# All four score chunks of a head in one visit of TensorE, with the eighth output tile between the second and third query product

## The chip, the cores and the metric

One core of one Trainium2 chip runs the kernel. The metric is device microseconds (us) of one execution. A profile is one execution taken by the hardware profiler; its span is a little shorter than its own measured time, because the time also holds what lies around the span.

Engines: PE is TensorE's matmul, PEld its weight load, DVE VectorE, ACT ScalarE, POOL GpSimd, SP SyncE (it only issues DMAs here). Each engine works through its own queue in order and waits on counters (semaphores) that other engines raise.

## The reference

Three residual blocks on `x` of 16 x 64 tokens by 512. The change lies in the first one, a cross attention:

```
queries = rope(layernorm(x) @ Wq.T)      # 32 heads of 128, in 8 groups of 4
keys    = rope(ctx @ Wk.T)               # 8 kv heads
values  = ctx @ Wv.T
attn    = softmax(causal(queries @ keys.T) / sqrt(128))
x       = x + (attn @ values) @ Wd.T
```

A self attention (32 heads of 16) and a gated low-rank feed-forward block follow; neither is touched.

## The kernel before

The keys and values of all 8 kv heads are computed first and spilled to HBM. Then the kernel goes over the kv heads g. The code of one step is `head(g, n, ...)`, written once for each engine: step 0 and step 6 are written out, steps 1 to 5 are a hardware loop, and step 7 has code of its own. Step g finishes the attention of kv head g and at the same time computes the rotated queries of head g+1. So one step has three interleaved streams, and the order in which the code lists them is the order in which each engine does them:

- **Query products.** The query projection is done in two halves p of seven products each (a Strassen-like scheme with split high and low parts: one product is six 128x512 matmuls). They accumulate in two PSUM banks, `A_BANK` (`pj[:,0]`) and `C_BANK` (`tp[:,1]`). The `stp` counter counts products. ACT copies parts aside (`part_copy` into `pc` and `u2`, counter `pcp`), DVE adds (`c_add`, counter `cadd`) and multiplies by the cosine (`t1_mul`, line 1087, counter `t1_done`), ACT swaps the halves (`swap`, lines 680 and 681, counter `swp`), POOL multiplies by the sine and adds into the query tile `qr` (lines 496 and 502, counter `rope`).
- **Attention of head g** in four chunks 0 to 3 of four batches each. PE computes scores (`scores_x`, line 1681, counter `scored`, 16 matmuls of 64 columns a chunk; the trace counts two passes of each, x64 for two chunks), DVE adds the mask and takes the maximum (`mask_max`, lines 1232 and 1234, counters `masked` and `maxed`), POOL subtracts it (line 520), ACT takes the exponential (line 805, `exped`), DVE sums and inverts (`sum_rec`, line 1247), POOL normalises (line 525, `normed`), PE transposes (line 1688 into `T_BANK`), ACT copies the transposed chunk (`p_copy`, line 809, `tp_c`), PE multiplies by the values (`pv_x`, line 1699, chunks 0 and 2 into `pv`, 1 and 3 into `sc`), ACT and DVE split the result in high and low parts.
- **Output tiles.** `out_x(g, j)`, j = 0 to 7 (line 1712, counter `outx`): 12 matmuls of 128x512 each into a bank given by `O_BANK`, added to `X` by DVE (`out_add`, line 1264, counter `x_done`). The weights `wdh`, `wdl` of these tiles are split anew in each step by ACT (`wdhi`, line 658) and DVE (`wd_split`, line 1259).

Before the change PE's step begins with the scores of chunks 0 and 1 in the banks `sc[:,0]` and `sc[:,1]`, then come the first product (`W_11`, A_BANK) and the second (`W_12`, C_BANK), the scores of chunks 2 and 3 in the same two `sc` banks once they are read out, the third product (`W_S2`, A_BANK), the transposes of chunk 0, the fourth product (`W_S1`, C_BANK), the transposes of chunk 1, the fifth product (`W_S3`, A_BANK; it needs ACT's copy `u2`), and the value products. It ends with the output tiles 4 to 7. POOL's step begins behind `w7_lo` (line 514, two instructions that split the query weights for the next step).

Of the kernel before, what the change touches and what calls it, by code (L numbers as in the profile page):

```python
# [7 lines left out]
ALU = mybir.AluOpType  # L8
ACT = mybir.ActivationFunctionType
AXX = mybir.AxisListType.X  # L10

P = 128
B, S, D = 16, 64, 512
# [48 lines left out]
def build(nc, x, ctxT, w_k, w_v, w_q, w_d, w_s, w_o, w_b, w_ag, w_eb, consts, bias_cols, bias_rows, b_thr,  # L62
          kscr, vscr, out):
    es = ExitStack()
    with es:
# [8 lines left out]
        sm4 = [sb(es, f"sm{i}", [P, 512]) for i in range(4)]  # L74
# [8 lines left out]
        mx = sb(es, "mx", [P, 4, 8])  # L83
# [119 lines left out]
        pj, sc, tp, pv = pb("pj"), pb("sc"), pb("tp"), pb("pv")  # L203
# [23 lines left out]
        stp, cadd, pcp = sem("stp"), sem("cadd"), sem("pcp")  # L227
# [34 lines left out]
            return t[:, c, :, :].rearrange("p n (a q) -> p a n q", q=S)  # L262


        N_SM = 4 * NKV
        N_SS = SCH * NSU
        XD0 = 7
# [2 lines left out]

        k_bank = [pj[:, 0, :], pj[:, 1, :], tp[:, 0, :], tp[:, 1, :]]
        A_BANK, B_BANK, C_BANK, T_BANK = pj[:, 0, :], pj[:, 1, :], tp[:, 1, :], tp[:, 0, :]
        O_BANK = [B_BANK, pv[:, 0, :], pv[:, 1, :], B_BANK, B_BANK, pv[:, 0, :], pv[:, 1, :], C_BANK]
        O6_BANK = [B_BANK, pv[:, 0, :], pv[:, 1, :], B_BANK, B_BANK, A_BANK, B_BANK, C_BANK]
        O7_BANK = [B_BANK, A_BANK, C_BANK, B_BANK, A_BANK, C_BANK, B_BANK, C_BANK]

# [16 lines left out]
        def bs(ap):  # L293
            return ap.rearrange("p (b s) -> p b s", s=S)
# [38 lines left out]
        def ri(m, k):  # L333
            return Q0 + 4 * m + k
# [321 lines left out]
        def _(act):  # L656
# [162 lines left out]
            def head(g, n, more, first=False):  # L819
                q = 4 * g  # L820

                def turn(p, k):
                    swap_q(k % 2, ri(2 * n + p, k), k, (C_BANK, cq[p], A_BANK, C_BANK)[k], 6 * n + 3 * p + 2)

                if first:
                    part_copy(pc, 14 * n + 1, A_BANK)
                exp(q, 0, X_SCALE)
                if not first:
                    part_copy(pc, 14 * n + 1, A_BANK)
                exp(q + 1, 1, X_SCALE)  # L830
                if first:
                    turn(0, 0)
                    wdhi(g, 0, wdh)
                else:
                    act.wait_ge(stp, 14 * n + 2)
                    wdhi(g, 0, wdh)
                    turn(0, 0)
                    p_copy(q, 0)
                    part_copy(u2, 14 * n + 3, A_BANK)
                if first:  # L840
                    part_copy(u2, 14 * n + 3, A_BANK)
                    p_copy(q, 0)
                part_copy(pc, 14 * n + 4, C_BANK)
                p_copy(q + 1, 1)
                exp(q + 2, 2, X_SCALE)
                exp(q + 3, 3, X_SCALE)
                c_hi(q, 0)
                wdhi(g, 1, wdh)
                turn(0, 1)
                c_hi(q + 1, 1, sc4)  # L850
                turn(0, 2)
                turn(0, 3)
                part_copy(pc, 14 * n + 8, A_BANK)
                if more:
                    w7_hi(2 * n + 2, 0, raw8, 14 * n + 7)
                else:
                    act.wait_ge(stp, 14 * n + 7)
                    wdhi(g + 1, 0, wd7h)
                    wdhi(g + 1, 1, wd7h)
                turn(1, 0)  # L860
                part_copy(u2, 14 * n + 10, A_BANK)
                p_copy(q + 2, 2)
                part_copy(pc, 14 * n + 11, C_BANK)
                p_copy(q + 3, 3)
                if not more:
                    turn(1, 1)
                c_hi(q + 2, 2)
                if more:
                    turn(1, 1)
                c_hi(q + 3, 3, sc4)  # L870
                turn(1, 2)
                turn(1, 3)
                if more:
                    w7_hi(2 * n + 3, 1, raw8, 14 * n + 14)
# [136 lines left out]
        def _(dve):  # L1011
# [214 lines left out]
            w7_sum(3)  # L1226
            first_add(7, 7)

            def mask_max(n, c):
                s3 = bs(sm4[c][:, :])  # L1230
                dve.wait_ge(scored, n + 1)
                dve.tensor_tensor(s3, bs(sc[:, c % 2, :]), mask3, ALU.add).then_inc(masked, 1)
                dve.wait_ge(masked, n + 1)
                dve.tensor_reduce(mx[:, c, :], s3, AXX, ALU.max).then_inc(maxed, 1)  # L1234

            def mask_max_s(n):
                c = n % 4
# [7 lines left out]
            def sum_rec(n, c):  # L1245
                dve.wait_ge(exped, n + 1)
                dve.tensor_reduce(zs[:, c, :], bs(sm4[c][:, :]), AXX, ALU.add).then_inc(summed, 1)  # L1247
                dve.wait_ge(summed, n + 1)
                dve.reciprocal(rz[:, c, :], zs[:, c, :]).then_inc(recd, 1)  # L1249
# [11 lines left out]

            def out_add(g, j, banks=O_BANK):
                dve.wait_ge(outx, 8 * g + j + 1)
                dve.tensor_tensor(X[:, j, :], X[:, j, :], banks[j], ALU.add).then_inc(x_done, 1)

            def head(g, n, more, first=False):
                q = 4 * g

                def c_mix(p, k):
                    m = 2 * n + p  # L1270
                    if k == 0:
                        c_add(7 * m + 2, 3 * m + 1, C_BANK, pc)
                    elif k == 1:
                        dve.wait_ge(swp, ri(m, 0) + 1)
                        c_add(7 * m + 5, 3 * m + 3, A_BANK, pc, cq[p])
                    else:
                        c_add(7 * m + 7, 3 * m + 2, C_BANK, u2)

                def t1_q(p, k):
                    m = 2 * n + p  # L1280
                    if k == 2:
                        dve.wait_ge(stp, 7 * m + 6)
                        t1_mul(0, ri(m, 2), A_BANK)
                    else:
                        dve.wait_ge(cadd, 3 * m + (0, 1, 0, 2)[k] + 1)
                        t1_mul(k % 2, ri(m, k), cq[p][:, :] if k == 1 else C_BANK)

                mask_max(q, 0)
                mask_max(q + 1, 1)
                if first:  # L1290
                    c_mix(0, 0)
                    t1_q(0, 0)
                    sum_rec(q, 0)
                    sum_rec(q + 1, 1)
                    for i in range(2):
                        dve.wait_ge(s_vs[i], 16 * NVT // 2)
                else:
                    sum_rec(q, 0)
                    c_mix(0, 0)
                    sum_rec(q + 1, 1)  # L1300
                    t1_q(0, 0)
                mask_max(q + 2, 2)
                mask_max(q + 3, 3)
                wd_split(g, 0, wdh, wdl)
                c_mix(0, 1)
                t1_q(0, 1)
# [36 lines left out]
                if more:  # L1343
                    w7_sum(2 * n + 3)
                    out_add(g, 4)
                    out_add(g, 5)
                    out_add(g, 6)
                    out_add(g, 7)

            head(0, 1, True, True)  # L1350
            with dve.Fori(1, NKV - 2) as g:
# [19 lines left out]
            sum_rec(q + 2, 2)  # L1371
            c_lo(q + 1, 1, sc4)
            sum_rec(q + 3, 3)
            out_add(g - 1, 7)
            out_add(g, 0, O7_BANK)
            out_stats(0)
            out_add(g, 1, O7_BANK)
# [175 lines left out]
        def _(pe):  # L1553
# [115 lines left out]
            for i in range(12, NVT):  # L1669
                v_tile(i)  # L1670

            def scores_x(g, j):
                h, c = j // 2, j % 2
                if h == 1:
                    pe.wait_ge(masked, 4 * g + j - 1)
                for b in range(4):
                    bb = 8 * h + 4 * c + b
                    for hp in range(2):
                        blk = (b // 2 * 2 + hp) * 2 + b % 2
                        for r in range(2):  # L1680
                            last = pe.matmul(sc[64 * r:64 * r + 64, c, blk * S:(blk + 1) * S],  # L1681
                                             qr[:, bb, 2 * hp + r, :], kr[:, bb, :], start=True, stop=True)
                last.then_inc(scored, 1)

# [32 lines left out]
            def head(g, n, more, first=False):  # L1717
# [4 lines left out]
                def added(j):  # L1722
                    pe.wait_ge(x_done, XD0 + 8 * g + j + 1)
# [1 line left out]
                m = 2 * n  # L1725
                pe.wait_ge(rope, Q0 + 6 if first else ri(m, 0))
                pe.wait_ge(s_kr, 16 * (g + 1))
                if not first:
                    pe.wait_ge(pv_lo, 4 * g)
                scores_x(g, 0)  # L1730
                scores_x(g, 1)
                pe.wait_ge(wlo, 2 * m + 1)
                if not first:
                    free(m)
                product(A_BANK, 0, W_11, X_11, True, False).then_inc(stp, 1)
                pe.wait_ge(swp, ri(m, 0))
                added(-1)
                product(C_BANK, 0, W_12, X_21, True, True).then_inc(stp, 1)
                if first:
                    pe.wait_ge(rope, ri(m, 0))  # L1740
                scores_x(g, 2)
                scores_x(g, 3)
                pe.wait_ge(wlo, 2 * m + 2)
                pe.wait_ge(pcp, 3 * m + 1)
                product(A_BANK, 0, W_S2, X_T2, False, False).then_inc(stp, 1)
# [6 lines left out]
                product(A_BANK, 0, W_S3, X_T3, False, False).then_inc(stp, 1)  # L1752

                added(-2)
                pv_x(g, 0, pv)
                pe.wait_ge(masked, 4 * g + 4)
                pv_x(g, 1, sc)
                pe.wait_ge(cadd, 3 * m + 2)
                product(A_BANK, 0, W_22, X_T4, False, True).then_inc(stp, 1)
                product(C_BANK, 0, W_S4, X_22, False, True).then_inc(stp, 1)  # L1760
                added(-4)
                out_x(g, 0)
                m = 2 * n + 1
                pe.wait_ge(wlo, 2 * m + 2)
# [26 lines left out]
                if more:  # L1791
                    out_x(g, 5)
                    out_x(g, 6)
                    pe.wait_ge(swp, ri(m, 3) + 1)
                    out_x(g, 7)

            head(0, 1, True, True)
            with pe.Fori(1, NKV - 2) as g:
# [388 lines left out]
```

## Time and profile before

| what | value |
|---|---|
| median of 3 runs | 706.79 us (705.87 to 707.06) |
| the profiled execution | 706.06 us, of it 704.2 us span |
| PE busy | 694.8 us (99%) |
| DVE, POOL, ACT busy | 516.4 (73%), 471.6 (67%), 373.0 us (53%) |
| granted TensorE clock | full in all 40 slices |
| chain that ended last | PE 83%, DVE 5%, POOL 4%, DMA 3%, issue 2%, ACT 2% |

The chain that ended last is followed back from the last instruction to what released each one. Rows of the timeline give an instruction's start and length; matmuls overlap in the array, so the start of the next one says more than the modelled end.

### The profile page before, as it was taken

Reading aid. Unit: us, or ns where it says so; the run is one execution under the profiler, and the core shown is the slowest. Engines: PE = TensorE matmul, PEld = TensorE weight load, DVE = VectorE, ACT = ScalarE, POOL = GpSimd, SP = SyncE. Lnnn points to the kernel's source line nnn. Section 1 sums busy time; section 2 is a strip of 40 time slices with the busy share of each in tenths; the row PEclk is TensorE's granted clock in tenths of the full one; section 3 lists DMA queues with packets and bytes.
Section 4 is the critical chain, followed back from the end, with each engine's and each line's share of the span. In section 5 each row is a group of like instructions: output and inputs, shape, how many; then the busy total and the mean of one; then the engine's idle time right before and its main releaser. Section 6 shows DMA issues by size and latency. Waiting matters only on the chain.

```text
span 704.2 us, 12879 instructions
## 1 busy us (share of the span) xinstructions
PE 694.8 (99%) x4841; PEld 564.0 (80%) x4841; DVE 516.4 (73%) x815; ACT 373.0 (53%) x560; POOL 471.6 (67%) x360
## 2 busy tenths in 40 slices
PE   8999999899999999999999999999999999999998
PEld 6887888688888888888888888887888888887886
DVE  5566988967767767857758758748668888899734
ACT  6356665634743743753653653654246777665220
POOL 2698155877777778778777877844525799985630
PEclk9999999999999999999999999999999999999999
DMA  7645613140400311310310312200300101011003
GB/s 263 221 150 176 172 46 106 75 164 17 135 31 18 132 35 38 106 45 30 104 45 30 104 45 65 87 16 2 104 2 1 46 31 33 2 47 46 16 1 119
DMA packets 25736, 51.08 MB, mean 73 GB/s; under 512 B 2400, under 2 KB 10720, under 8 KB 25696
## 3 DMA queue, kind: packets, MB, share of 16 engines
q1 hardware_dynamic: 25696, 50.53, 21.8%
q8 instruction: 27, 0.44, 0.3%
q14 instruction: 13, 0.11, 0.1%
HBM read 40.04 MB, written 10.49 MB: 72 GB/s over the span
## 4 chain that ended last, share of the span: by engine, by line
PE 83%; DVE 5%; POOL 4%; DMA 3%; issue 2%; ACT 2%; SPq 1%; DVEq 0%; POOLq 0%; ACTq 0%
PE pj L1625 12%; PE pv L1712 10%; PE pj L1712 10%; PE pj L1816 9%; PE tp L1625 8%; PE sc L1681 4%; PE tp L1712 4%; PE pj L2000 3%; PE pv L1611 3%; PE sc L1866 2%; PE tp L1879 2%; PE pv L1890 2%; PE pv L1699 2%; PE tp L1688 2%; PE sc L1699 2%
## 5 line engine op out<-in xcount | busy, mean ns | idle before, releaser
L496 POOL TENSOR_TENSOR sw<-sw,cst 128x512 f32<-128x512 f32 x72 | 96.9, 1345 | 42.3 <-ACT sw L681 42.0
L520 POOL TENSOR_TENSOR sm<-sm,mx 128x512 f32<-128x512 f32 x64 | 73.0, 1147 | 29.6 <-DVE mx L1234 16.0
L525 POOL TENSOR_TENSOR sm<-sm,rz 128x512 f32<-128x512 f32 x64 | 70.7, 1120 | 27.0 <-DVE rz L1249 27.0
L502 POOL TENSOR_TENSOR qr<-t,sw 128x512 f32<-128x512 f32 x54 | 73.9, 1369 | 7.7
L1625 PE MATMUL tp<-x,w 128*128 128x512 f32 x288 | 74.5, 395 | 0.0
L805 ACT ACTIVATE sm<-sm 128x512 f32<-128x512 f32 x64 | 40.1, 633 | 53.4 <-POOL sm L520 53.1
L514 POOL TENSOR_TENSOR w<-raw,w 128x896 fp32r<-128x896 f32 x24 | 50.3, 2118 | 26.0 <-ACT w L658 26.0
L1816 PE MATMUL pj<-xh,ws 128*128 128x512 f32 x192 | 64.6, 402 | 0.2 <-ACT kb L899 0.2
L1625 PEld LDWEIGHTS tp<-x,w 128*128 128x128 f32 x288 | 53.0, 188 | 10.8
L658 ACT ACTIVATE w<-raw 128x1792 fp32r<-128x1792 f32 x15 | 25.6, 1705 | 59.7 <-DVE raw L1109 59.7
L1625 PE MATMUL pj<-xt,w 128*128 128x512 f32 x192 | 51.7, 407 | 0.0
L1625 PE MATMUL pj<-x,w 128*128 128x512 f32 x192 | 50.6, 399 | 0.4 <-DVE w L1132 0.4
L1247 DVE TENSOR_REDUCE zs<-sm 128x8 f32<-128x512 f32 x64 | 42.7, 666 | 6.9 <-ACT sm L805 6.6
L680 ACT ACTIVATE sw<-tp 64x512 f32<-64x512 f32 x36 | 21.5, 596 | 41.4 <-DVE t L1087 29.8
L1625 PEld LDWEIGHTS pj<-xt,w 128*128 128x128 f32 x192 | 33.9, 188 | 10.6 <-issue 4.6
L1816 PEld LDWEIGHTS pj<-xh,ws 128*128 128x128 f32 x192 | 36.0, 188 | 7.9 <-ACT kb L899 0.6
L1625 PEld LDWEIGHTS pj<-x,w 128*128 128x128 f32 x192 | 34.9, 188 | 8.4 <-DVE w L1132 0.9
L1712 PE MATMUL pv<-wdh,ch 128*128 128x512 f32 x104 | 40.5, 389 | 0.0
L1712 PE MATMUL pv<-wdh,cl 128*128 128x512 f32 x104 | 40.5, 389 | 0.0
L1712 PE MATMUL pv<-wdl,ch 128*128 128x512 f32 x104 | 40.5, 389 | 0.0
L1611 PE MATMUL pv<-wv,cxh 128*128 128x512 f32 x128 | 39.6, 390 | 0.0
L1712 PE MATMUL pj<-wdh,ch 128*128 128x512 f32 x92 | 36.2, 394 | 1.8 <-DVE wdl L1259 1.2
(279 smaller groups left out, 1849.6 us busy)
## 6 DMA issues: line engine op xcount, KB each, us to landing
rawd<-in_w_d SPq DMA_DIRECT2D x16, 512.0 KB, 3.4
raw<-in_w_q SPq DMA_DIRECT2D x15, 512.0 KB, 3.3
kscr<-sm SPq DMA_DIRECT2D x16, 256.0 KB, 2.1
vscr<-sm SPq DMA_DIRECT2D x16, 256.0 KB, 2.6
kr<-kscr SPq DMA_DIRECT2D x8, 512.0 KB, 3.2
vv<-vscr SPq DMA_DIRECT2D x16, 256.0 KB, 3.5
raw<-in_w_v SPq DMA_DIRECT2D x4, 512.0 KB, 3.9
X<-in_x SPq DMA_DIRECT2D x4, 512.0 KB, 6.8
```

What stands on the lines that cost most here:

```text
L496: pool.tensor_tensor(bs(sw[par][:, :]), bs(sw[par][:, :]), rep(cst[:, C_SIN:C_SIN + S], HB), ALU.mult).then_inc(sin_done, 1)
L502: pool.tensor_tensor(o, bs(t1[par][:, :]), bs(sw[par][:, :]), ALU.add).then_inc(rope, 1)
L514: pool.tensor_tensor(w7[p][:, 1, c], raw8[:, 1:8, :].rearrange("p n c -> p (n c)")[:, c], w7[p][:, 0, c].bitcast(F32), ALU.subtract).then_ ...
L520: pool.tensor_tensor(s3, s3, per_group(mx[:, c, :], 8), ALU.subtract).then_inc(subbed, 1)
L525: pool.tensor_tensor(s3, s3, per_group(rz[:, c, :], 8), ALU.mult).then_inc(normed, 1)
L805: act.activation(sm4[c][:, :], sm4[c][:, :], ACT.Exp, scale=scale).then_inc(exped, 1)
L1247: dve.tensor_reduce(zs[:, c, :], bs(sm4[c][:, :]), AXX, ALU.add).then_inc(summed, 1)
L1611: last = pe.matmul(pv[:, vi % 2, :], a[:, k, tok], wv[gg][:, r, k, :], start=(k == 0 and part == 0), stop=(k == KT - 1 and part == 2))
L1625: last = pe.matmul(bank, a, r, start=(start and k == 0 and part == 0), stop=(stop and k == 1 and part == 2), skip_group_check=True)
L1681: last = pe.matmul(sc[64 * r:64 * r + 64, c, blk * S:(blk + 1) * S], qr[:, bb, 2 * hp + r, :], kr[:, bb, :], start=True, stop=True)
L1712: last = pe.matmul(banks[j], a[:, c, at + r, :], w[:, r, :], start=(r == 0 and part == 0), stop=(r == REP - 1 and part == 2))
L1816: last = pe.matmul(pj[:, k % 2, :], ws[t][:, part // 2, i, c], (xl if part == 1 else xh)[:, i, tok], start=(m == 0), stop=(m == 3 * KT - 1))
```

## The change

For every step that is not the first (the five of the loop and step 6), PE computes the scores of all four chunks at the start of the step, in the order 2, 0, 1, 3, into four different banks: chunk 2 into C_BANK, 0 and 1 into the two `sc` banks, 3 into `pv[:,0]`. The output tile 7 of the step before leaves the end of that step: it now stands between the second and the third product and uses `B_BANK`. DVE's order and ACT's order follow. Step 0 keeps its two visits, but hands its tile 7 on to step 1.

```diff
+        SC_LOOP = [sc[:, 0, :], sc[:, 1, :], tp[:, 1, :], pv[:, 0, :]]
-        O_BANK = [B_BANK, pv[:, 0, :], ..., pv[:, 1, :], C_BANK]
+        O_BANK = [B_BANK, pv[:, 0, :], ..., pv[:, 1, :], B_BANK]
...
@@ ScalarE
-                    act.wait_ge(stp, 14 * n + 2)
+                    turn(0, 0)
+                    act.wait_ge(outx, 8 * g)
                     wdhi(g, 0, wdh)
-                    turn(0, 0)
                     p_copy(q, 0)
                     part_copy(u2, 14 * n + 3, A_BANK)
@@ VectorE, a step that is not the first
-                mask_max(q, 0)
-                mask_max(q + 1, 1)
+                    mask(q, 2, SC_LOOP)
+                    mask(q + 1, 0, SC_LOOP)
+                    dve.wait_ge(masked, q + 2)
+                    maximum(0)
+                    mask(q + 2, 1, SC_LOOP)
+                    dve.wait_ge(masked, q + 3)
+                    maximum(1)
+                    maximum(2)
                     sum_rec(q, 0)
                     c_mix(0, 0)
+                    t1_q(0, 0)
                     sum_rec(q + 1, 1)
-                    t1_q(0, 0)
-                mask_max(q + 2, 2)
-                mask_max(q + 3, 3)
+                    mask(q + 3, 3, SC_LOOP)
+                    dve.wait_ge(masked, q + 4)
+                    maximum(3)
+                    out_add(g - 1, 7)
...
-                    out_add(g, 7)
@@ TensorE, a step that is not the first
                     pe.wait_ge(pv_lo, 4 * g)
-                scores_x(g, 0)
-                scores_x(g, 1)
+                    scores_x(g, 2, SC_LOOP)
+                    scores_x(g, 0, SC_LOOP)
+                    scores_x(g, 1, SC_LOOP)
+                    added(-3)
+                    scores_x(g, 3, SC_LOOP)
...
                 product(A_BANK, 0, W_11, X_11, True, False).then_inc(stp, 1)
                 pe.wait_ge(swp, ri(m, 0))
-                added(-1)
+                if not first:
+                    pe.wait_ge(masked, 4 * g + 1)
                 product(C_BANK, 0, W_12, X_21, True, True).then_inc(stp, 1)
...
-                scores_x(g, 2)
-                scores_x(g, 3)
+                    added(-4)
+                    out_x(g - 1, 7)
                 pe.wait_ge(wlo, 2 * m + 2)
                 pe.wait_ge(pcp, 3 * m + 1)
                 product(A_BANK, 0, W_S2, X_T2, False, False).then_inc(stp, 1)
...
                 added(-2)
+                pe.wait_ge(masked, 4 * g + 4)
                 pv_x(g, 0, pv)
-                pe.wait_ge(masked, 4 * g + 4)
                 pv_x(g, 1, sc)
...
-                added(-4)
+                added(-1)
                 out_x(g, 0)
...
-                    pe.wait_ge(swp, ri(m, 3) + 1)
-                    out_x(g, 7)
```

On PE, at the start of step 6 as it is written out (the branch row is the end of the loop), the order before is this. `sc`, `pj`, `tp` and `pv` are PSUM tiles, `tp<-x,w` is a product into C_BANK, `pj<-x,w` one into A_BANK.

```order
L1798 COMPARE_AND_BRANCH
L1681 MATMUL sc<-kr,qr 64x64 [waits pv_lo,s_kr,rope]
L1681 MATMUL sc<-kr,qr 64x64 x31
L1625 MATMUL pj<-x,w 128x512 [waits swp,t1_done,wlo]
L1625 MATMUL pj<-x,w 128x512 x5
L1625 MATMUL tp<-x,w 128x512 [waits x_done,swp]
L1625 MATMUL tp<-x,w 128x512 x5
L1681 MATMUL sc<-kr,qr 64x64 [waits masked]
L1681 MATMUL sc<-kr,qr 64x64 x15
L1681 MATMUL sc<-kr,qr 64x64 [waits masked]
L1681 MATMUL sc<-kr,qr 64x64 x15
L1625 MATMUL pj<-x,w 128x512 [waits pcp,wlo]
```

In the changed kernel the same place reads as follows; the last three rows are the first of the twelve matmuls of tile 7, and the third product comes behind them.

```order
L1827 COMPARE_AND_BRANCH
L1702 MATMUL tp<-kr,qr 64x64 [waits pv_lo,s_kr,rope]
L1702 MATMUL tp<-kr,qr 64x64 x15
L1702 MATMUL sc<-kr,qr 64x64 x32
L1702 MATMUL pv<-kr,qr 64x64 [waits x_done]
L1702 MATMUL pv<-kr,qr 64x64 x15
L1646 MATMUL pj<-x,w 128x512 [waits swp,t1_done,wlo]
L1646 MATMUL pj<-x,w 128x512 x5
L1646 MATMUL tp<-x,w 128x512 [waits masked,swp]
L1646 MATMUL tp<-x,w 128x512 x5
L1733 MATMUL pj<-wdh,ch 128x512 [waits x_done]
L1733 MATMUL pj<-wdh,cl 128x512
```

The second visit of the scores is gone, the two waits on `masked` ahead of it too, and the rows of tile 7 stand where it was.

On ACT, behind the branch at the loop's end, the order before is:

```order
L805 ACTIVATE sm0<-sm0 128x512 [waits subbed]
L719 ACTIVATE pc<-pj 128x512 [waits stp]
L805 ACTIVATE sm1<-sm1 128x512 [waits subbed]
L658 ACTIVATE wdh<-rawd0 128x1024 [waits s_rd0,stp]
L680 ACTIVATE sw0<-tp 64x512 [waits rope,t1_done]
L681 ACTIVATE sw0<-tp 64x512
L809 ACTIVATE pt0<-tp 128x512 [waits tp_t]
L719 ACTIVATE u2<-pj 128x512 [waits stp]
```

In the changed kernel the same stretch is:

```order
L809 ACTIVATE sm0<-sm0 128x512 [waits subbed]
L723 ACTIVATE pc<-pj 128x512 [waits stp]
L809 ACTIVATE sm1<-sm1 128x512 [waits subbed]
L684 ACTIVATE sw0<-tp 64x512 [waits rope,t1_done]
L685 ACTIVATE sw0<-tp 64x512
L662 ACTIVATE wdh<-rawd0 128x1024 [waits s_rd0,outx]
L813 ACTIVATE pt0<-tp 128x512 [waits tp_t]
L723 ACTIVATE u2<-pj 128x512 [waits stp]
```

The split of the output weights (`wdh`) moved from ahead of the swap to behind it, and waits for tile 7 (`outx`), which still reads the old weights.

## Rows read from the trace of the kernel before

**Rows 1.** The page, busy us (share of the span) and instructions of TensorE.
```profile
PE 694.8 (99%) x4841; PEld 564.0 (80%) x4841; DVE 516.4 (73%) x815; ACT 373.0 (53%) x560; POOL 471.6 (67%) x360
```

**Rows 2.** One step of the loop as a window, busy us of each engine.
```profile
core 0: us, PE busy (x) PEld busy (x) DVE busy (x) ACT busy (x) POOL busy (x), PEclk, DMA share, GB/s
...
276.25:327.79 51.54, 51.54 (x358) 41.89 (x360) 37.04 (x50) 27.03 (x38) 39.30 (x29) 1.00 0.18 61
```

**Rows 3.** Timeline of PE, step 3: start us, length us, line, out<-in, count.
```profile
273.37 0.39 PE L1712 MATMUL tp<-wdh,ch 128*128 128x512 f32 x1
...
275.86 0.39 PE L1712 MATMUL tp<-wdl,ch 128*128 128x512 f32 x1
276.18 2.08 PE L1681 MATMUL sc<-kr,qr 128*64 128x64 f32 x64
278.19 1.66 PE L1625 MATMUL pj<-x,w 128*128 128x512 f32 x6
279.69 1.52 PE L1625 MATMUL tp<-x,w 128*128 128x512 f32 x6
281.14 2.08 PE L1681 MATMUL sc<-kr,qr 128*64 128x64 f32 x64
283.15 1.66 PE L1625 MATMUL pj<-x,w 128*128 128x512 f32 x6
284.65 0.60 PE L1688 MATMUL tp<-cst,sm 128*128 128x128 f32 x4
285.06 1.65 PE L1625 MATMUL tp<-x,w 128*128 128x512 f32 x6
286.55 0.60 PE L1688 MATMUL tp<-cst,sm 128*128 128x128 f32 x4
286.90 1.64 PE L1625 MATMUL pj<-xt,w 128*128 128x512 f32 x6
288.47 1.13 PE L1699 MATMUL pv<-pt,vv 64*128 64x256 f32 x8
```

**Rows 4.** Timeline of PE, step 6: the transposes of chunk 0 and the fourth product.
```profile
439.30 0.60 PE L1688 MATMUL tp<-cst,sm 128*128 128x128 f32 x4
439.66 1.64 PE L1625 MATMUL tp<-x,w 128*128 128x512 f32 x6
```

**Rows 5.** Timeline of POOL around the start of step 3.
```profile
271.01 1.55 POOL L502 TENSOR_TENSOR qr<-t,sw 128x512 f32<-128x512 f32 x1
274.75 4.17 POOL L514 TENSOR_TENSOR w<-raw,w 128x896 fp32r<-128x896 f32 x2 [2.18 <-ACT w L658]
278.87 1.05 POOL L520 TENSOR_TENSOR sm<-sm,mx 128x512 f32<-128x512 f32 x1
...
281.62 1.04 POOL L525 TENSOR_TENSOR sm<-sm,rz 128x512 f32<-128x512 f32 x1 [0.39 <-DVE rz L1249]
```

**Rows 6.** Timeline of DVE in step 3 (the last two in its second half).
```profile
273.37 1.27 DVE L1264 TENSOR_TENSOR X<-X,pv 128x512 f32<-128x512 f32 x2
...
281.58 0.70 DVE L1140 TENSOR_TENSOR tp<-tp,pc 128x512 f32<-128x512 f32 x1
...
283.01 0.68 DVE L1087 TENSOR_TENSOR t<-tp,cst 128x512 f32<-128x512 f32 x1
...
303.97 0.69 DVE L1140 TENSOR_TENSOR tp<-tp,pc 128x512 f32<-128x512 f32 x1
304.80 0.69 DVE L1087 TENSOR_TENSOR t<-tp,cst 128x512 f32<-128x512 f32 x1
```

**Rows 7.** Timeline of ACT in step 3.
```profile
281.80 1.04 ACT L658 ACTIVATE wdh<-rawd 128x1024 fp32r<-128x1024 f32 x1
283.81 0.59 ACT L680 ACTIVATE sw<-tp 64x512 f32<-64x512 f32 x1 [0.96 <-DVE t L1087]
284.41 0.59 ACT L681 ACTIVATE sw<-tp 64x512 f32<-64x512 f32 x1
285.29 0.60 ACT L809 ACTIVATE pt<-tp 128x512 f32<-128x512 f32 x1 [0.29 <-PE tp L1688]
285.79 0.59 ACT L719 ACTIVATE u<-pj 128x512 f32<-128x512 f32 x1
```

More of the change, by code:

```diff
@@ L262, in by_bank @@
             return t[:, c, :, :].rearrange("p n (a q) -> p a n q", q=S)
+        SC_FIRST = [sc[:, 0, :], sc[:, 1, :], sc[:, 0, :], sc[:, 1, :]]
+        SC_LOOP = [sc[:, 0, :], sc[:, 1, :], tp[:, 1, :], pv[:, 0, :]]
         N_SM = 4 * NKV
@@ L272, in build @@
         A_BANK, B_BANK, C_BANK, T_BANK = pj[:, 0, :], pj[:, 1, :], tp[:, 1, :], tp[:, 0, :]
-        O_BANK = [B_BANK, pv[:, 0, :], pv[:, 1, :], B_BANK, B_BANK, pv[:, 0, :], pv[:, 1, :], C_BANK]
+        O_BANK = [B_BANK, pv[:, 0, :], pv[:, 1, :], B_BANK, B_BANK, pv[:, 0, :], pv[:, 1, :], B_BANK]
         O6_BANK = [B_BANK, pv[:, 0, :], pv[:, 1, :], B_BANK, B_BANK, A_BANK, B_BANK, C_BANK]
@@ L1227, in _, with mask, maximum @@
             first_add(7, 7)
+            def mask(n, c, banks):
+                dve.wait_ge(scored, n + 1)
+                dve.tensor_tensor(bs(sm4[c][:, :]), bs(banks[c]), mask3, ALU.add).then_inc(masked, 1)
+            def maximum(c):
+                dve.tensor_reduce(mx[:, c, :], bs(sm4[c][:, :]), AXX, ALU.max).then_inc(maxed, 1)
             def mask_max(n, c):
-                s3 = bs(sm4[c][:, :])
-                dve.wait_ge(scored, n + 1)
-                dve.tensor_tensor(s3, bs(sc[:, c % 2, :]), mask3, ALU.add).then_inc(masked, 1)
+                mask(n, c, SC_FIRST)
                 dve.wait_ge(masked, n + 1)
-                dve.tensor_reduce(mx[:, c, :], s3, AXX, ALU.max).then_inc(maxed, 1)
+                maximum(c)
             def mask_max_s(n):
@@ L1286, in t1_q @@
                         t1_mul(k % 2, ri(m, k), cq[p][:, :] if k == 1 else C_BANK)
-                mask_max(q, 0)
-                mask_max(q + 1, 1)
                 if first:
+                    mask_max(q, 0)
+                    mask_max(q + 1, 1)
                     c_mix(0, 0)
@@ L1296, in head @@
                         dve.wait_ge(s_vs[i], 16 * NVT // 2)
-                else:
+                    mask_max(q + 2, 2)
+                    mask_max(q + 3, 3)
+                else:
+                    mask(q, 2, SC_LOOP)
[6 more added lines that the diff above has]
+                    maximum(2)
                     sum_rec(q, 0)
                     c_mix(0, 0)
+                    t1_q(0, 0)
                     sum_rec(q + 1, 1)
-                    t1_q(0, 0)
-                mask_max(q + 2, 2)
-                mask_max(q + 3, 3)
+                    mask(q + 3, 3, SC_LOOP)
+                    dve.wait_ge(masked, q + 4)
+                    maximum(3)
+                    out_add(g - 1, 7)
                 wd_split(g, 0, wdh, wdl)
@@ L1373, in _ @@
             sum_rec(q + 3, 3)
-            out_add(g - 1, 7)
+            out_add(g - 1, 7, O6_BANK)
             out_add(g, 0, O7_BANK)
@@ L1670, in _, with scores_x @@
                 v_tile(i)
-            def scores_x(g, j):
+            def scores_x(g, j, banks=SC_FIRST):
                 h, c = j // 2, j % 2
-                if h == 1:
+                if h == 1 and banks is SC_FIRST:
                     pe.wait_ge(masked, 4 * g + j - 1)
@@ L1680, in scores_x @@
                         for r in range(2):
-                            last = pe.matmul(sc[64 * r:64 * r + 64, c, blk * S:(blk + 1) * S],
+                            last = pe.matmul(banks[j][64 * r:64 * r + 64, blk * S:(blk + 1) * S],
                                              qr[:, bb, 2 * hp + r, :], kr[:, bb, :], start=True, stop=True)
@@ L1727, in head @@
                 pe.wait_ge(s_kr, 16 * (g + 1))
-                if not first:
+                if first:
+                    scores_x(g, 0)
+                    scores_x(g, 1)
+                else:
                     pe.wait_ge(pv_lo, 4 * g)
-                scores_x(g, 0)
-                scores_x(g, 1)
+                    scores_x(g, 2, SC_LOOP)
[3 more added lines that the diff above has]
+                    scores_x(g, 3, SC_LOOP)
                 pe.wait_ge(wlo, 2 * m + 1)
@@ L1740, in head @@
                     pe.wait_ge(rope, ri(m, 0))
-                scores_x(g, 2)
-                scores_x(g, 3)
+                    scores_x(g, 2)
+                    scores_x(g, 3)
+                else:
+                    added(-4)
+                    out_x(g - 1, 7)
                 pe.wait_ge(wlo, 2 * m + 2)
```

## The prediction

> **What bounds the kernel now.** I read the page first: TensorE (PE) is busy for 694.8 of 704.2 us, the others for at most three quarters [rows 1]. Busy alone does not make it the bound, so I cut the loop into its steps. All five last 51.54 to 51.56 us, and PE has an instruction in flight in all of it; the nearest other engine, POOL, works for 39.3 us [rows 2]. So a step gets shorter only by what leaves PE's queue, as long as nobody else becomes late for it. Then I read PE's timeline around the start of a step row by row, to see what lies between the matmuls [rows 3], and last the timelines of POOL, DVE and ACT in the same stretch [rows 5 to 7], to see how early each of PE's inputs is ready. That last part decides this case, because the matmuls themselves stay the same in number.
>
> **What a visit of the scores costs.** The pace of 128x512 matmuls is (275.86 - 273.37)/11 = 0.226 us, so six of them, a product, take 1.36 and tile 7, twelve, 2.72. From the first product to the second it is 278.19 to 279.69, 1.50 us: 0.14 more than the pace, paid by the first product behind scores [rows 3]. From the second product to the second visit it is 1.45, 0.09 over the pace, and tile 7 shows the same: it starts at 273.37, is through at 276.09, and the first visit starts at 276.18. A visit of two chunks lasts 2.01 (276.18 to 278.19, 281.14 to 283.15). So a visit costs 0.23 us beside its own matmuls, and the change has one visit where there were two. The new neighbours (second product, tile 7, third product) are all the same form of matmul, which follow each other at the pace.
>
> Here the Trainium skill speaks against a gain: "TensorE: Matmul & The Clock Gate", Part 2, step 5, says that the drain of one matmul overlaps the fill of the next, so that a stream goes on at the pace of its columns. By that alone there is no seam to save and the sum of the merging is 0. The rows show 1.50 against 1.36 at a change of form, so the trace agrees for like neighbours and not at the seam.
>
> **PE's new step, from rows 3.** Tile 6 is through at 273.37. The visit starts 0.09 later, at 273.46, and lasts 2 x 2.01: first product 277.48, second 278.98 (1.50), tile 7 at 280.34, third product 283.06, transposes of chunk 0 at 284.42. These take 0.36 where nothing is late: in the trace of step 6 it is 439.30 to 439.66 [rows 4]. In the loop it is 0.41 today (284.65 to 285.06), because the swap on ACT ends at 285.00 [rows 7]. So: fourth product 284.78, second transposes 286.27 (1.49), fifth product 286.62 (0.35), value product 288.19 (1.57). Today it starts at 288.47 [rows 3]. If nothing is late a loop step gains **0.28 us** and step 6 gains 0.23, as its transposes have no 0.05 to give back. Sum: 5 x 0.28 + 0.23 = **1.63 us**.
>
> **Who could be late, in PE's order.**
> - *The scores' start* moves to 2.72 us earlier against the last rotated query. POOL's last rotation ends at 271.01 + 1.55 = 272.56 [rows 5], the visit wants it at 273.46. Cover: 0.90 us.
> - *Chunk 3's bank* is free when tile 5 has been added; the pair of tiles 5 and 6 ends on DVE at 274.64 [rows 6], chunk 3 begins at 273.46 + 3 x 1.0 = 276.5. *The second product* now waits for chunk 2's mask: that chunk is scored by 274.5, DVE is free at 274.64 and needs 0.7 for an instruction of this size, the product starts at 278.98. Both cost nothing, with 1.8 and over 3 us of cover.
> - *Chunk 0's softmax.* Its maximum comes earlier, but POOL cannot start: the split of query weights holds it to 274.75 + 4.17 = 278.92, and the subtraction starts at 278.87 already today [rows 5]. So this chain keeps its times: normalised at 281.62 + 1.04 = 282.66, wanted by the transposes at 284.42. The time by which PE runs ahead is not won here; it is only not needed.
> - *The fourth product* needs the swap. DVE's add stays at 281.58. The cosine product now follows directly, 0.83 behind it as in the second half (303.97 to 304.80), so at 282.41 and not 283.01 [rows 6]; done 283.10, swap 0.12 later as today, so 283.22 to 284.41, wanted at 284.78. That is why I count the 0.05 as regained. Chunk 1's sum and reciprocal move behind it; they fit today into the 1.43 us from the add to the cosine product, so they are done by 283.10 + 1.43 = 284.5 and the chunk normalised in 1.04 more by 285.6, wanted at 286.27: 0.7 us of cover.
> - *The fifth product* needs the copy `u2`, and this one is tight. Today ACT splits the output weights while it waits for the swap (281.80 to 282.84), for nothing. Now the split stands behind the swap: it starts at 284.42 (its tile 7 is through at 283.3) and takes 1.04, to 285.46. Behind it wait the copy of chunk 0 and then `u2`. Two copies in a row start 0.50 apart though one lasts 0.60 [rows 7], so the first starts between 285.36 (same overlap of 0.10) and 285.58 (a full gap of 0.12, as ahead of the swap). `u2` starts 0.50 and ends 1.09 later: 286.45 to 286.67, and PE follows an ACT end by 0.06 (285.00 to 285.06). That is 286.51 to 286.73 against 286.62 wanted: **0 to 0.11 us late**. Today the cover is 0.52 (286.38 against 286.90). I take 0, because plain ACT instructions in this queue do overlap; with 0.11 the sum falls to 1.63 - 6 x 0.11 = 0.97.
> - *Off PE.* Tile 7's addition and chunk 3's mask lie on DVE behind 284.5, three instructions of about 0.7 us; nothing wants them before the value product (288.19) and tile 0 behind it. SP issues the next keys' load sooner, right behind the query-weight load; both are wanted a step or half a step later. POOL's second pair of subtractions stays behind chunk 1's normalisation, and what follows it feeds the rotation of the next queries, which PE's second half wants.
>
> Everything behind the value product hangs on PE and moves with it, so what a step gains stays.
>
> **Against the measured times.** From the profiled execution, 706.06 = 704.2 span + 1.86 around it, the sum gives 704.4. That execution lies 0.73 under the median of the runs; the four times shown have a mean of 706.4, and 1.6 less gives **704.8 us**, which I forecast; the likeliest case alone holds 704.1 to 705.8. About 0.2%, 1.4 us, is what a measurement of this kernel tells from no change, and the forecast lies just beyond it.
>
> **The rivals.**
> 1. *ACT's chain eats the gain* (no change). If the weight split costs the fifth product 0.15 to 0.3 us a step, 0.9 to 1.8 of the 1.63 go: 705.7 to 706.6. For it: cover falls from 0.52 to about nothing. Against: it needs more than every gap in rows 7 at its upper end.
> 2. *The seam is no cost of the visit* (no change), the rule above as a mechanism: what the rows show as 0.14 and 0.09 would be paid anyway, by waiting weight loads around the first two products. Then only the swap's 5 x 0.05 = 0.25 is left: 706.2. Against: both visits show the same 0.14 (283.15 to 284.65 is 1.50 too), behind different waits.
> 3. *The rotated queries come late at the step's start* (slower). The scores want them 2.72 us sooner. Beyond 0.90 us each further us is one of PE's; it decides from 0.90 + 0.28 = 1.2 us on, and with 1.5 us a step loses 0.3, six of them 1.9: 708.3. For it: this chain crosses four engines and has lost two thirds of its cover. Against: nothing that the change moves stands ahead of that addition in any queue.
>
> **Chances.** Forecast 0.60, rival 1 0.22, rival 2 0.08, rival 3 0.10. The forecast lies across the bound of 0.2% with its lower part (copies late by over 0.04), so I give it 0.48 faster and 0.12 same. Rivals 1 and 2 are same, except that 0.02 of rival 1 goes past break-even; of rival 3, 0.07 are slower by over 0.2% and 0.03 the same. Faster 0.48, same 0.43, slower 0.09. The range reaches from 703.9 (the lowest run, 705.87, less the sum is 704.2, and a little scatter below it) to 706.7 (the upper end of rival 1; rival 2 lies inside).
>
> **What the profile of the changed kernel would show.** One row of scores of x128, 4.0 us long, at each step's start, beginning 0.09 behind tile 6; tile 7 between the second and third product at the pace; transposes to fourth product 0.36; fifth product within 0.1 of 0.35 behind the second transposes; steps of 51.26 to 51.37 us. A fifth product more than 0.1 late, released by ACT's `u` copy, shows rival 1; steps of 51.5 us without any such wait show rival 2; a gap ahead of the scores, released by POOL's query addition, shows rival 3. The prediction fails if one of these waits is over 0.1 us in each step.

## The result, and the profile after

| kernel | median us | runs | ratio to the kernel before, 95% interval |
|---|---|---|---|
| before | 705.68 (704.56 to 707.06) | 7 | |
| changed | 702.79 (702.45 to 705.12) | 7 | 0.9966 [0.9954, 0.9978] |

The changed kernel is faster by 0.34%, 2.4 us (the two medians lie 2.9 apart). The forecast was 1.6 us (0.23%) and 704.8 us with a range from 703.9, so the direction was right, the gain was forecast too small, and the median lies below the range. The profiled execution of the changed kernel took 705.12 us with a span of 703.1; it is the slowest of its seven runs, and the part on the level, below, shows why that does not touch the steps.

One step of the loop, from the first score of step 3 to that of step 4, as a window:

```profile
core 0: us, PE busy (x) PEld busy (x) DVE busy (x) ACT busy (x) POOL busy (x), PEclk, DMA share, GB/s
273.80:325.00 51.20, 51.20 (x358) 41.81 (x357) 37.24 (x51) 26.79 (x39) 39.27 (x28) 1.00 0.18 61
```

It was 51.54 [rows 2]. PE still has an instruction in flight in all of it, at a granted clock of 1.00, with the same count: what is gone is time between matmuls. The five loop steps last 51.11, 51.16, 51.20, 51.19 and 51.18 us, where all were 51.54 to 51.56 and 51.26 to 51.37 was forecast.

PE's timeline of the same step, to be laid beside [rows 3] (the last matmul of tile 6, the scores, products on `pj` and `tp`, the first and last matmul of tile 7, transposes `tp<-cst,sm`):

```profile
273.49 0.39 PE L1733 MATMUL pv<-wdl,ch 128*128 128x512 f32 x1
273.80 1.15 PE L1702 MATMUL tp<-kr,qr 128*64 128x64 f32 x32
274.79 2.04 PE L1702 MATMUL sc<-kr,qr 128*64 128x64 f32 x64
276.65 1.10 PE L1702 MATMUL pv<-kr,qr 128*64 128x64 f32 x32
277.69 1.66 PE L1646 MATMUL pj<-x,w 128*128 128x512 f32 x6
279.18 1.52 PE L1646 MATMUL tp<-x,w 128*128 128x512 f32 x6
280.54 0.39 PE L1733 MATMUL pj<-wdh,ch 128*128 128x512 f32 x1
...
283.03 0.39 PE L1733 MATMUL pj<-wdl,ch 128*128 128x512 f32 x1
283.26 1.53 PE L1646 MATMUL pj<-x,w 128*128 128x512 f32 x6
284.62 0.60 PE L1709 MATMUL tp<-cst,sm 128*128 128x128 f32 x4
284.98 1.64 PE L1646 MATMUL tp<-x,w 128*128 128x512 f32 x6
286.45 0.65 PE L1709 MATMUL tp<-cst,sm 128*128 128x128 f32 x4
286.86 1.66 PE L1646 MATMUL pj<-xt,w 128*128 128x512 f32 x6
288.45 1.13 PE L1720 MATMUL pv<-pt,vv 64*128 64x256 f32 x8
```

The whole visit of four chunks lasts 3.89 us (273.80 to 277.69), not twice 2.01. The first product still pays 0.14 on coming out (277.69 to 279.18 is 1.49), going in still costs 0.09 (tile 6 is through at 273.71). Tile 7 and its neighbours follow at the pace: 279.18, 280.54, 283.26, 284.62. The fourth product comes 0.36 behind the first transposes, not 0.41. The fifth comes 0.41 behind the second transposes, where it was 0.35: it is 0.06 late.

The cause of that is on ACT, where `wdh` now stands between the swap and the two copies (to be laid beside [rows 7]):

```profile
283.56 0.59 ACT L684 ACTIVATE sw<-tp 64x512 f32<-64x512 f32 x1 [1.62 <-DVE t L1091]
284.16 0.59 ACT L685 ACTIVATE sw<-tp 64x512 f32<-64x512 f32 x1
284.78 1.06 ACT L662 ACTIVATE wdh<-rawd 128x1024 fp32r<-128x1024 f32 x1
285.75 0.58 ACT L813 ACTIVATE pt<-tp 128x512 f32<-128x512 f32 x1
286.22 0.59 ACT L723 ACTIVATE u<-pj 128x512 f32<-128x512 f32 x1
```

The `u` copy ends at 286.81 and the fifth product starts 0.05 later, at 286.86.

From the end of tile 6 to the first value product PE takes 288.45 - 273.71 = 14.74 us, where it took 288.47 - 273.37 = 15.10 [rows 3], although tile 7 is inside both. That is 0.36 us; 0.02 of it is lost again behind the value product, so that the whole of this step is 0.34 shorter.

### The profile page after: what moved, and what is told of

Its sections match the earlier page's. It is cut to its first block, busy times and chain, and to the rows that moved or that the text cites. A ratio compares the mean times of both kernels' runs of the same rounds, so it can differ in the third digit from the quotient of the medians.

```text
span 703.1 us, 12868 instructions
## 1 busy us (share of the span) xinstructions
PE 693.3 (99%) x4841; PEld 563.6 (80%) x4841; DVE 517.9 (74%) x815; ACT 371.7 (53%) x560; POOL 471.2 (67%) x360
## 4 chain that ended last, share of the span: by engine, by line
PE 85%; DVE 4%; POOL 4%; DMA 3%; issue 2%; ACT 1%; SPq 1%; POOLq 0%; DVEq 0%; ACTq 0%
PE pj L1733 13%; PE pj L1646 12%; PE pv L1733 10%; PE pj L1845 9%; PE tp L1646 9%; PE pj L2029 3%; PE pv L1632 3%; PE sc L1895 2%; PE tp L1908 2%; PE pv L1919 2%; PE pv L1720 2%; PE sc L1702 2%; PE tp L1709 2%; PE sc L1720 2%; POOL sm L506 2%
## 5 line engine op out<-in xcount | busy, mean ns | idle before, releaser
L1733 PE MATMUL pj<-wdh,ch 128*128 128x512 f32 x116 | 45.6, 393 | 1.9 <-DVE wdl L1269 1.2
L1733 PE MATMUL pj<-wdl,ch 128*128 128x512 f32 x116 | 45.2, 390 | 0.0
L1733 PE MATMUL pj<-wdh,cl 128*128 128x512 f32 x116 | 45.1, 389 | 0.0
```

Of the source, the lines that this page charges most:

```text
L1733: last = pe.matmul(banks[j], a[:, c, at + r, :], w[:, r, :], start=(r == 0 and part == 0), stop=(r == REP - 1 and part == 2))
```

## The experiments

The first score of step 1 and of step 7 mark off the six steps that the change touches. In the table, "steps" is the length of a loop step, "six steps" the time from the end of step 0's tile 6 (the first score of step 1, or for the kernel before the start of tile 7, 2.72 earlier) to step 7's first score (left out for the last four). Where a kernel has one run, its steps come from the one trace, and no ratio is given.

| kernel | steps us | six steps us | span us | ratio to before |
|---|---|---|---|---|
| before | 51.55 | 306.6 | 704.2 | |
| changed | 51.11 to 51.20 | 304.4 | 703.1 | 0.9966 [0.9954, 0.9978] |
| two_visits | 51.51 | 306.4 | 702.5 | 0.9999 [0.9987, 1.0011] |
| three_visits | 51.87 | 308.6 | 705.3 | one run, 707.40 us (before: 705.51) |
| late_split | 51.10 to 51.16 | 304.1 | 700.9 | 0.9964 [0.9954, 0.9974] |
| tile7_stays | 52.59 | | 710.5 | 1.0084 [1.0066, 1.0103] |
| half_tile | 51.71 to 51.75 | | 706.0 | one run, 708.16 us (before: 707.07) |
| quarter_tile | 52.38 to 52.45 | | 708.3 | one run, 710.18 us (before: 707.07) |
| half_tile_late_split | 51.51 | | 703.1 | one run, 705.08 us (before: 706.47) |

The theory after the result (V): a visit of the scores has a fixed price, and more of it than the prediction counted lies inside the visit. Its rivals: the four banks changed the pace of the scores (B), or the gain comes from tile 7's new place (T).

**The visit cut in two.**

```diff
                     scores_x(g, 0, SC_LOOP)
-                    scores_x(g, 1, SC_LOOP)
-                    added(-3)
-                    scores_x(g, 3, SC_LOOP)
...
                 product(A_BANK, 0, W_11, X_11, True, False).then_inc(stp, 1)
                 pe.wait_ge(swp, ri(m, 0))
                 if not first:
+                    scores_x(g, 1, SC_LOOP)
+                    added(-3)
+                    scores_x(g, 3, SC_LOOP)
                     pe.wait_ge(masked, 4 * g + 1)
```

> The changed kernel with its one visit of the scores cut in two: chunks 2 and 0 at the step's start, chunks 1 and 3 between the first and the second product. Banks, tile 7 and the other engines stay as in the changed kernel. Theory V (a visit has a fixed price of its own: 0.09 us going in, 0.14 coming out, and about 0.13 in its first matmuls, 0.36 together): a loop step of 51.18 us becomes about 51.5, the length before the change, and the whole about 2 us slower than the changed kernel, ratio to the kernel before 0.999 to 1.001. Rival B (the 0.13 comes from spreading the chunks over four banks instead of two): the step grows only by the seams, 0.23, to 51.36 to 51.41. Rival T (the place of tile 7 is what pays): the step stays at 51.2.

```profile
271.87 1.15 PE L1702 MATMUL tp<-kr,qr 128*64 128x64 f32 x32
272.86 1.10 PE L1702 MATMUL sc<-kr,qr 128*64 128x64 f32 x32
273.89 1.66 PE L1646 MATMUL pj<-x,w 128*128 128x512 f32 x6
275.48 1.15 PE L1702 MATMUL sc<-kr,qr 128*64 128x64 f32 x32
276.46 1.10 PE L1702 MATMUL pv<-kr,qr 128*64 128x64 f32 x32
277.49 1.66 PE L1646 MATMUL tp<-x,w 128*128 128x512 f32 x6
```

Everything else of the changed kernel is in place, tile 7 too, and the whole gain is gone: 51.51 us a step, ratio 0.9999. Each visit lasts 2.01 to 2.02 again, with the four banks, so B falls. T alone does not give the gain. V stands, with one correction: what is hidden in a visit is not all in its first matmuls, as the part on the prediction shows.

**Three visits.** The second visit, of chunk 1, stands ahead of the second product, the third, of chunk 3, ahead of tile 7.

```diff
                     scores_x(g, 2, SC_LOOP)
                     scores_x(g, 0, SC_LOOP)
-                    scores_x(g, 1, SC_LOOP)
-                    added(-3)
-                    scores_x(g, 3, SC_LOOP)
...
+                    scores_x(g, 1, SC_LOOP)
...
+                    added(-3)
+                    scores_x(g, 3, SC_LOOP)
```

> The changed kernel with three visits: chunks 2 and 0, then the first product, chunk 1, the second product, chunk 3, tile 7. Theory V: two more visits than the changed kernel, so the step is 51.18 plus 2 x 0.36, about 51.85 us, less up to 0.05 because the fifth product is then no longer late: 51.8 to 51.9. Rival B: 51.18 plus 2 x 0.23, 51.6 to 51.65. Rival T: 51.2.

The steps are 51.87 us, inside what V expected. The third visit costs 0.36 us over the second; the second costs 0.40 over one, counted from the steps of 51.11 in which the fifth product is on time. The visit of a single chunk, between two products:

```profile
275.27 1.66 PE L1646 MATMUL pj<-x,w 128*128 128x512 f32 x6
276.86 1.15 PE L1702 MATMUL sc<-kr,qr 128*64 128x64 f32 x32
277.94 1.66 PE L1646 MATMUL tp<-x,w 128*128 128x512 f32 x6
```

One chunk lasts 1.08 us, two 2.02, four 3.89: each chunk adds about 0.94, and 0.14 is paid once. With 0.09 going in and 0.14 on the product behind (275.27 to 276.86 is 1.59 against 1.36 at the pace) a visit costs 0.37 us beside its chunks.

**ACT's split out of the way.**

```diff
                     turn(0, 0)
-                    act.wait_ge(outx, 8 * g)
-                    wdhi(g, 0, wdh)
                     p_copy(q, 0)
                     part_copy(u2, 14 * n + 3, A_BANK)
+                    act.wait_ge(outx, 8 * g)
+                    wdhi(g, 0, wdh)
```

> The changed kernel, only ScalarE's split of the output weights moved behind the copies of chunk 0 and of u, so that it no longer stands ahead of what the fifth product waits for. Theory V with the copy as the cause of the late fifth product: the second transposes are followed by the fifth product after 0.35 instead of 0.41 us, steps of 51.11 to 51.14 us, 0.2 to 0.4 us less in all. Rival: VectorE's split of the same weights, which comes ahead of the add for the next query product, is now late and holds that add, so that PE's later products wait and the step grows beyond 51.2.

```profile
284.51 0.60 PE L1709 MATMUL tp<-cst,sm 128*128 128x128 f32 x4
284.87 1.64 PE L1646 MATMUL pj<-xt,w 128*128 128x512 f32 x6
```

The fifth product follows after 0.36, and the five steps last 51.10 to 51.16 us, so the split was what made it late. In the traces the six steps take 0.2 us less than in the changed kernel (304.13 against 304.36). The measured ratio, 0.9964, cannot be told from the changed kernel's. VectorE's half of the split stayed hidden. By the traces this is the best version found.

**Tile 7 left where it was.** One visit, but the third chunk in B_BANK, and nothing between the second and third product; tile 7 stands at the end of the step, in C_BANK, as before the change.

```diff
-        SC_LOOP = [sc[:, 0, :], sc[:, 1, :], tp[:, 1, :], pv[:, 0, :]]
+        SC_LOOP = [sc[:, 0, :], sc[:, 1, :], pj[:, 1, :], pv[:, 0, :]]
...
+                    scores_x(g, 0, SC_LOOP)
+                    scores_x(g, 1, SC_LOOP)
+                    added(-4)
                     scores_x(g, 2, SC_LOOP)
-                    scores_x(g, 0, SC_LOOP)
-                    scores_x(g, 1, SC_LOOP)
                     added(-3)
                     scores_x(g, 3, SC_LOOP)
...
-                    added(-4)
-                    out_x(g - 1, 7)
...
+                    out_x(g, 7)
```

> One visit of all four chunks, but output tile 7 stays at the end of the step in its old bank, chunk 2 scored into B_BANK instead, chunks in the order 0, 1, 2, 3, and the split of the output weights ahead of the swap as before the change. Theory V: the place of tile 7 does not matter, only the number of visits; steps of 51.1 to 51.2 us and a ratio to the kernel before of 0.996 to 0.997. Rival T (tile 7 between the second and third product is what gives the softmax chain its time): PE waits for the swap or for the normalised chunk ahead of the transposes or the fourth product, step 51.35 us or more.

This missed: 52.59 us a step and 0.8% slower than the kernel before. PE's timeline shows where:

```profile
283.95 1.52 PE L1643 MATMUL tp<-x,w 128*128 128x512 f32 x6
285.31 1.53 PE L1643 MATMUL pj<-x,w 128*128 128x512 f32 x6
286.67 0.60 PE L1706 MATMUL tp<-cst,sm 128*128 128x128 f32 x4
288.49 1.67 PE L1643 MATMUL tp<-x,w 128*128 128x512 f32 x6 [1.22 <-ACT sw L685]
```

and DVE's timeline, then ACT's, what the fourth product waits for:

```profile
285.60 0.70 DVE L1144 TENSOR_TENSOR tp<-tp,pc 128x512 f32<-128x512 f32 x1 [1.65 <-PE tp L1643]
286.44 0.69 DVE L1091 TENSOR_TENSOR t<-tp,cst 128x512 f32<-128x512 f32 x1
```

On ACT, behind the cosine product:

```profile
287.24 0.59 ACT L684 ACTIVATE sw<-tp 64x512 f32<-64x512 f32 x1 [0.59 <-DVE t L1091]
287.84 0.59 ACT L685 ACTIVATE sw<-tp 64x512 f32<-64x512 f32 x1
```

The second product ends at 285.31. DVE's addition (which had waited 1.65 us for it), the cosine product and the two halves of the swap follow one on the other, and the fourth product can start at 288.49: 3.18 us, in which PE has only the third product and the transposes, 1.36 + 0.36. The lost 1.46 is the surplus over 51.11 (1.48). Before the change the second visit of the scores lay in this gap and covered the chain, but for 0.05 us, unseen. So V and T are both half of the answer: the visit's price is what is saved, and tile 7 is what makes it possible to save it.

**Half and a quarter of tile 7 as filler.** The rest of the tile stays at the end of its own step. (In the quarter `3` stands for `2`.)

```diff
-                    added(-4)
-                    out_x(g - 1, 7)
+                    out_x(g - 1, 7, first=2)
...
+                    added(4)
+                    out_x(g, 7, end=2)
```

> The changed kernel with the first half of output tile 7 (6 of its 12 matmuls) left at the end of the step before, so that 1.36 us instead of 2.72 stand between the second and third product. In the run in which the whole tile stayed, the end of the second product and the start of the fourth lay 3.18 us apart, with a wait for the swap; that chain (add, cosine, swap) is taken as fixed. Theory C (the filler only has to cover this chain): 1.36 + 1.36 + 0.36 = 3.08 us of work against 3.18, so the fourth product is 0.10 late; with up to 0.15 more because the half tile waits at the step's end for VectorE's addition of tile 4, steps of 51.2 to 51.4 us. Rival P (the whole tile has to stand there, for instance because the other place costs by itself): a step near 51.9, half way to the 52.59 of the tile left behind.

> The same with three quarters of tile 7 left behind and 3 matmuls, 0.68 us, between the second and third product. Theory C: 0.68 + 1.36 + 0.36 = 2.40 us of work against 3.18, the fourth product 0.78 late: steps of 51.9 to 52.1 us, with PE waiting for the swap. Rival P: 52.2 to 52.3.

Both came out above what the chain alone gives, 51.72 and 52.42 us, and the numbers of theory C missed; so did those of P. The half tile, from the second product on:

```profile
281.77 1.52 PE L1646 MATMUL tp<-x,w 128*128 128x512 f32 x6
284.49 1.53 PE L1646 MATMUL pj<-x,w 128*128 128x512 f32 x6
285.86 0.60 PE L1709 MATMUL tp<-cst,sm 128*128 128x128 f32 x4
286.32 1.65 PE L1646 MATMUL tp<-x,w 128*128 128x512 f32 x6
287.96 0.65 PE L1709 MATMUL tp<-cst,sm 128*128 128x128 f32 x4
288.37 1.65 PE L1646 MATMUL pj<-xt,w 128*128 128x512 f32 x6
```

The fourth product is late by 0.10 (0.46 for 0.36), as expected, and by 0.77 with the quarter. But the chain goes on: behind the swap ACT splits the weights before it copies, so the second transposes come 0.17 late (1.64 for 1.47) and the fifth product 0.06. Another 0.25 is lost at the end of the step, where the half tile waits for VectorE's addition of tile 4 (it ends at 274.74):

```profile
274.44 0.39 PE L1733 MATMUL pv<-wdl,ch 128*128 128x512 f32 x1
274.80 0.50 PE L1733 MATMUL pj<-wdh,ch 128*128 128x512 f32 x1
275.14 0.40 PE L1733 MATMUL pj<-wdh,cl 128*128 128x512 f32 x1
```

To tell this from a price of the place itself, the half tile ran again with the split behind the copies, as in late_split.

> The half tile again (6 matmuls of tile 7 left at the end of the step before), with ScalarE's split of the output weights behind the copies of chunk 0 and of u. The half tile alone gave steps of 51.73 us: 0.25 of the surplus over 51.11 is PE's wait for the addition of tile 4 ahead of the half tile, 0.10 the late fourth product, 0.23 the late second transposes and fifth product, which theory C puts down to the split standing ahead of the copies. Theory C: these 0.23 go, steps of 51.45 to 51.52 us, the fourth product still 0.10 late. Rival P (the place of the half tile costs by itself): the step stays above 51.65.

```profile
283.67 0.60 PE L1709 MATMUL tp<-cst,sm 128*128 128x128 f32 x4
284.13 1.66 PE L1646 MATMUL tp<-x,w 128*128 128x512 f32 x6
285.63 0.60 PE L1709 MATMUL tp<-cst,sm 128*128 128x128 f32 x4
285.98 1.64 PE L1646 MATMUL pj<-xt,w 128*128 128x512 f32 x6
```

The steps are 51.51 us, as theory C expected: the fourth product keeps its 0.10, the second transposes lose theirs (1.50), the fifth product follows after 0.35. Rival P falls at the size it had. What is left of it is the wait for the addition of tile 4 at the step's end: of the 0.40 us over 51.11, about 0.27 still lie there.

## Why the prediction was wrong

*The price of a visit* is the step that failed. The term was 0.23 us: 0.09 going in and 0.14 coming out, both found again. It took "its own matmuls" of two chunks to be 2.01 and of four twice that. The cut visits show that 0.14 of every visit is paid once, whatever its length, so the four chunks last 3.89 and the term is 0.37. One length alone, 2.01 for two chunks, does not show this, but the single matmuls do, and the trace of the kernel before already held them. There the pairs of score matmuls start 0.058 us apart, 1.87 for the 32 pairs of two chunks; the second pair comes 0.107 behind the first, and the product 0.158 behind the last pair. In [rows 3] the last score starts at 276.18 + 2.08 - 0.22 = 278.04 and the product only at 278.19. So 0.05 is lost at the start of a visit and 0.10 at its end. Why a change of form costs this is not shown: the scores differ from the products in the columns that they stream, in the size of their weights (128x64) and in their two passes, and no run separates these.

*The step's sum* was 0.28 in the loop; PE's 15.10 became 14.74, so it is 0.36. The difference: 0.13 from the shorter visit, 0.02 from the second transposes (1.47, not 1.49), 0.01 from the first product, less 0.06 for the late fifth product and 0.02 behind it (1.59 to the value product, not 1.57). Where the fifth product is on time, as in step 1, a step gains 0.44: 0.37 for the visit, 0.05 for the fourth product, 0.02 for the transposes. Six steps take 306.6 - 304.4 = 2.2 to 2.3 us less in the traces, where 1.63 was forecast, and the runs give 2.4 (1.6 to 3.2 by the interval).

*The fifth product* was named as the tight one, 0 to 0.11 late, and 0 was taken. It is 0.06, in the later loop steps; in step 1 and in step 6 it is on time (51.11 us in step 1). late_split shows that the split ahead of the copies is the cause. ACT kept the early end of its forecast: the `u` copy ends 286.81 - 273.71 = 13.10 us behind tile 6, where 286.45 - 273.37 = 13.08 was worked out. But PE wants it 0.16 sooner than forecast, for the most part because the visit is shorter, so the mis-sized term also used up this cover. Rival 1 was this mechanism at a larger size.

*The fourth product's 0.05* came back, through the cosine product put ahead of chunk 1's sum: it starts 0.83 behind the addition, as forecast (281.92 and 282.75).

```profile
280.96 0.69 DVE L1257 TENSOR_REDUCE zs<-sm 128x8 f32<-128x512 f32 x1 [1.70 <-ACT sm L809]
...
281.92 0.70 DVE L1144 TENSOR_TENSOR tp<-tp,pc 128x512 f32<-128x512 f32 x1
282.75 0.69 DVE L1091 TENSOR_TENSOR t<-tp,cst 128x512 f32<-128x512 f32 x1
```

*The start of the scores.* PE never waited for the rotated queries: POOL's last addition ends at 271.35 + 1.55 = 272.90 and the visit starts at 273.80, the 0.90 of cover that was forecast. Rival 3 did not occur.

```profile
271.35 1.55 POOL L506 TENSOR_TENSOR qr<-t,sw 128x512 f32<-128x512 f32 x1
```

*Rival 2*, that the seam is no cost of the visit, would have left steps of 51.5 us. They are 51.11 to 51.20, and each visit more costs 0.36 to 0.40 us, shown with two and with three. By the Trainium skill ("TensorE: Matmul & The Clock Gate", Part 2, step 5) the drain of one matmul overlaps the fill of the next. The trace agrees for like neighbours (279.18, 280.54, 283.26 and 284.62 are at the pace) and not where the form changes.

*Tile 7* was costed as a move without a price, and its cover was not named. The prediction held the swap against the fourth product with tile 7 in place (284.41 against 284.78), but did not say that the second visit had hidden this chain and that tile 7 must go on hiding it. In the changed kernel the swap ends at 284.75 and the fourth product starts at 284.98: 0.23 us are left of the 0.37 forecast, again because PE comes sooner. The chain is even longer here than in tile7_stays, 4.21 us from the end of the second product (280.54) to the end of the swap, since DVE's addition stands behind the sum of chunk 0, which waited for ACT's exponential (the row of 280.96 above). So the number did not suffer, with these 0.23 us to spare.

*The level.* The absolute forecast started from a mean of 706.4 for the kernel before; over 7 runs its median is 705.68, and beside the experiments 705.51 over 19. So 0.7 of the 2.0 us between the forecast and the median is the level, and 0.6 to 0.7 is the gain of the steps. Either one put right alone gives about 704.1, inside the range; it took both, and some 0.6 more by which the medians lie further apart than the traces' steps explain. No run says where this rest comes from. Where the scatter comes from can be seen in the traces: in the kernels that share the code up to there, the first score of step 1 lies between 168.86 (two_visits) and 171.53 us (changed), while from step 7's first score to the end all nine kernels take 227.1 to 227.2. So runs differ ahead of the steps. PE's idle time for the first context tiles differs between these traces (1.0 us in the changed kernel, none in two_visits), and so does the wait for DVE's `cq` (0.7 and none): together 1.7 of the 2.7 us. The rest was not tried.

## What to carry to other kernels

Count the changes of matmul form in a saturated TensorE's queue and price one from visits of different lengths, or from the starts of the single matmuls: entry, start and exit together cost 0.37 us here, and matmuls of one form that follow each other cost nothing beyond their pace. Before a block is taken out of a queue, ask which chain of other engines it was hiding, from which instruction to which, and put at least that much independent work there; one filler in the right place turned 0.8% slower into 0.34% faster. Where a wait moves an instruction behind a producer in an in-order queue, look at what now stands behind it: the split cost little (0.06 us a step) while the chain ahead of it was early, and 0.21 when it was late (51.72 against 51.51).

## What the runs showed of the hardware

- A visit of 64-column score matmuls among 128x512 products: 1.08, 2.02 and 3.89 us for one, two and four chunks, in all the banks tried; 0.14 to 0.15 of it once per visit (0.05 at its start, 0.10 at its end), and 0.14 more on the product behind.
- On ACT, two copies in a row start 0.47 to 0.50 us apart though each is shown as 0.58 to 0.60; a copy starts 0.97 behind the start of a 1.06 us split. From the end of the `u` copy to PE's start it was 0.05 us.
- Matmuls behind PE's wait for the addition of tile 4 start 0.34 and then 0.24 apart (half_tile) before they are back at the pace of 0.23.
